# Two gated cross-attention layers, one with a mixture of experts: the order of the block accumulation, the transfers of the stacks and the order of the prologue are changed

### Which function is being tuned?

```python
    x = x + jnp.tanh(g_xattn[0]) * _L0_xattn_ref(_layernorm(x, axis=-1), ctx_2048, ctx_2048, L0_xattn_encoding, L0_xattn_Wq, L0_xattn_bq, L0_xattn_Wk, L0_xattn_bk, L0_xattn_Wv, L0_xattn_bv, L0_xattn_Wm, L0_xattn_bm)
    x = x + jnp.tanh(g_ffn[0]) * _L0_ffn_ref(_layernorm(x, axis=-1), L0_ffn_gate_weight, L0_ffn_gate_up_proj, L0_ffn_down_proj)
    x = x + jnp.tanh(g_xattn[1]) * _L1_xattn_ref(_layernorm(x, axis=-1), ctx_2048, ctx_2048)
    x = x + jnp.tanh(g_ffn[1]) * _L1_ffn_ref(_layernorm(x, axis=-1), L1_ffn_weight1, L1_ffn_weight2, L1_ffn_weight3)

    # _L0_xattn_ref
        scores = jnp.einsum('bdhn,bdhm->bhnm', q, k) / np.float32(np.sqrt(HD))
        prob = jax.nn.softmax(scores, axis=-1)
        x = jnp.einsum('bhnm,bdhm->bdhn', prob, v)
        out = jnp.einsum('oi,bin->bon', Wm, x.reshape(b, d_model, n)) + bm[None, :, None]

    # _L0_ffn_ref, for each of 32 experts
            gu = x @ w_gu.T
            g, u = jnp.split(gu, 2, axis=-1)
            h = jax.nn.silu(g) * u
            return (acc + h @ w_d.T * ce[:, None], None)
```

### What was edited?

`accumulate` is called in step 6, 9, 0 and 3 of a period, behind `weigh` and ahead of the second part of `nf4_step` and of `w_low`; before it was the first thing in step 7, 10, 1 and 4. In the last period pairs 0 to 3 are turned back in steps 7, 8, 10 and 11; before, pairs 0 to 2 in steps 8, 9 and 11, and pair 3 behind the period. The rows of a stack stand two apart, on 96 partitions, and are fetched by six transfers, with the key part repeated by the source's pattern; before, there were nine transfers to 48 adjoining rows. The third `unstack` waits until the first batch's maxima are in `Qst`. `rstd_of` for the last four batches moves ahead of `split_max` of batch 0 and `split` of batch 3.

```diff
-Q_RUNS = ((0, 0, 3), (3, 0, 2), (5, 0, 1))
-K_RUNS = tuple((t, j, 1) for t, (i, j) in enumerate(TERMS))
+RUNS = ((0, 3), (3, 2), (5, 1))
...
-        BACK = {8: (0,), 9: (1,), 11: (2,), None: range(4, B // 2)}
+        BACK = {7: (0,), 8: (1,), 10: (2,), 11: (3,), None: range(4, B // 2)}
...
+                if rb == 2:
+                    sp.wait_ge(max_ready, 16)
                 if rb >= 1:
-                    hold(sp, stack_ready, b * 144)
-                for q, (st, runs) in enumerate(((Qst, Q_RUNS), (Kst, K_RUNS))):
-                    for t, i, n in runs:
-                        rows = slice(L0_HD * t, L0_HD * (t + n))
-                        sp.dma_start(st[rows, slot, :, :].rearrange("p h n -> p (h n)"),
-                                     st_scratch[slot][q, i:i + n].rearrange("i d x -> (i d) x")).then_inc(stack_ready, 16)
+                    hold(sp, stack_ready, b * 96)
+                for t, n in RUNS:
+                    rows = slice(2 * L0_HD * t, 2 * L0_HD * (t + n), 2)
+                    for q, st in enumerate((Qst, Kst)):
+                        part = TERMS[t][q]
+                        if q:
+                            src = st_scratch[slot][q, part].unsqueeze(1).to_broadcast([L0_HD, n, L0_HEADS * D])
+                        else:
+                            src = st_scratch[slot][q, part:part + n].rearrange("i d x -> d i x")
+                        sp.dma_start(st[rows, slot, :, :].rearrange("p h n -> p (h n)"), src).then_inc(stack_ready, 16)
...
             split(pool, nc.gpsimd, 2, 2, copied(6), copied(7))
+            rstd_of(12, 4, 16, 3)
             split_max(0, 0, front_count(MAX_FROM - 1, "dve"))
             split(pool, nc.gpsimd, 3, 3, copied(MAX_FROM + 1), copied(MAX_FROM + 2))
-            rstd_of(12, 4, 16, 3)
...
-                    if i % 3 == 1 and rs >= LAG + 3:
-                        accumulate(*((p, (i - 7) // 3) if i >= 7 else (p - 1, (i + 5) // 3)))
                     if rs >= 3:
                         gate(s, rs)
                     if weight is not None:
                         nf4_step(weight, (rp - 1) * STEPS + i - 1, False)
                     if rs >= 2:
                         weigh(s - 2, rs - 2, p if i >= 2 else p - 1)
+                    if i % 3 == 0 and rs >= LAG + 2:
+                        accumulate(*((p, i // 3 - 2) if i >= 6 else (p - 1, i // 3 + 2)))
...
             accumulate(PERIODS - 1, BLOCKS - 2)
-            add_experts(3)
             for pair in (4, 5):
...
             project_down(PERIODS * STEPS - 4, PERIODS * STEPS - 4)
-            back(3)
             pe.wait_ge(acc_done, ACC_ALL - 2)
```

More of the change, by code:

```diff
@@ L442, in stack @@
                 if rb >= 3:
-                    hold(sp, stack_ready, b * 144 - 288)
+                    hold(sp, stack_ready, b * 96 - 192)
                 if rb >= 1:
@@ L1578, in write_row @@
                 if h == 0:
-                    pe.wait_ge(stack_ready, b * 144 + 144)
+                    pe.wait_ge(stack_ready, b * 96 + 96)
                 free(b0, rb0, n)
```

### Where does the old version spend its time?

The page is one execution under the profiler, slowest core; times in us unless marked ns, Lnnn a source line. Parts: engine busy times, 40 slices in busy tenths (PEclk is TensorE's granted clock), DMA queues, the critical chain, the costliest instruction groups (busy, mean ns, idle before and its releaser), DMA issues.

```text
span 1074.0 us, 18377 instructions
## 1 busy us (share of the span) xinstructions
PE 915.5 (85%) x6039; PEld 662.3 (62%) x6039; DVE 750.6 (70%) x1312; ACT 422.0 (39%) x687; POOL 357.7 (33%) x475
## 2 busy tenths in 40 slices
PE   4589999999867799999999999999953578778997
PEld 3255556565535577777877787778842355555775
DVE  6567887888864658886788668875564488865554
ACT  4055665665554233223322333232213044435453
POOL 7644554554023032222222222222355242413000
PEclk9589999999987899999999999999985699998999
DMA  6523533434103173132322232213017889850001
GB/s 184 101 51 74 98 72 78 92 76 77 32 6 86 32 212 102 57 91 72 98 63 83 78 93 68 59 59 90 1 46 129 93 90 103 91 48 2 21 20 39
DMA packets 76567, 79.74 MB, mean 74 GB/s; under 512 B 20778, under 2 KB 62026, under 8 KB 74970
## 3 DMA queue, kind: packets, MB, share of 16 engines
q1 hardware_dynamic: 72618, 76.47, 34.8%
q10 hardware_dynamic: 3888, 2.49, 1.2%
HBM read 56.02 MB, written 9.73 MB: 61 GB/s over the span
## 4 chain that ended last, share of the span: by engine, by line
PE 66%; DVE 14%; DMA 9%; POOL 4%; issue 4%; SPq 2%; ACT 2%; DVEq 0%; ACTq 0%; POOLq 0%
PE psum L1691 12%; PE psum L1693 12%; PE psum L1692 12%; PE psum L1624 6%; PE psum L1610 4%; PE psum L1974 4%; DMA Qst<-max_rows 4%; DVE row_max L1108 4%; PE psum L1582 3%; DMA Qg<-rows_m 3%; PE psum L1836 2%; DVE acc L1320 2%; PE psum L1839 2%; PE psum L1945 2%; DVE maxg L1449 2%
## 5 line engine op out<-in xcount | busy, mean ns | idle before, releaser
L681 POOL TENSOR_TENSOR hid_lo<-hid,hid_hi 128x512 fp32r<-128x512 f32 x96 | 123.6, 1288 | 336.0 <-ACT hid_hi L938 336.0
L1108 DVE TENSOR_REDUCE row_max<-psum 128x2 f32<-128x512 f32 x256 | 160.0, 684 | 34.7 <-PE psum L1582 34.1
L1691 PE MATMUL psum<-XT_hi,wgu_hi 128*128 128x512 f32 x384 | 155.0, 404 | 0.1
L1693 PE MATMUL psum<-XT_hi,wgu_lo 128*128 128x512 f32 x384 | 150.7, 392 | 0.0
L1692 PE MATMUL psum<-XT_lo,wgu_hi 128*128 128x512 f32 x384 | 150.3, 391 | 0.0
L869 ACT ACTIVATE probs<-psum 128x1024 f32<-128x1024 f32 x128 | 124.3, 1022 | 62.6 <-PE psum L1610 54.0
L946 ACT ACTIVATE silu_g<-psum 128x512 f32<-128x512 f32 x96 | 57.4, 598 | 205.7 <-PE psum L1693 203.4
L1254 DVE TENSOR_TENSOR gated<-psum,silu_g 128x512 f32<-128x512 f32 x96 | 66.1, 688 | 100.8 <-PE psum L1693 82.2
L1582 PE MATMUL psum<-Kst,Qst 96*128 96x256 bf16 x512 | 94.3, 290 | 14.9 <-DMA Kst<-st_scratch 9.7
L1610 PE MATMUL psum<-Qst,Kst 128*128 128x256 bf16 x512 | 81.1, 284 | 20.3 <-DMA Qst<-max_rows 18.2
L1691 PE MATMUL psum<-hid_hi,wd_hi 128*128 128x512 f32 x192 | 77.8, 405 | 15.9 <-DVE acc L1320 15.2
(11 more groups left out here) (279 smaller groups left out, 1682.9 us busy)
## 6 DMA issues: line engine op xcount, KB each, us to landing
share<-comb_scratch SPq DMA_DIRECT2D x64, 192.0 KB, 3.0
share<-comb_scratch SPq DMA_DIRECT2D x64, 128.0 KB, 3.0
st_scratch<-parts SPq DMA_DIRECT2D x16, 384.0 KB, 4.5
Kst<-st_scratch SPq DMA_DIRECT2D x96, 64.0 KB
Qg<-parts_g SPq DMA_DIRECT2D x48, 128.0 KB, 6.3
Kg<-parts_g SPq DMA_DIRECT2D x48, 128.0 KB, 6.8
share<-comb_scratch SPq DMA_DIRECT2D x64, 64.0 KB, 2.6
Qst<-st_scratch SPq DMA_DIRECT2D x16, 192.0 KB
```

The source lines that it names most:

```text
L681: nc.gpsimd.tensor_tensor(hid_lo[:, rs % 3, :], hid[:, rs % 2, :], hid_hi[:, rs % 3, :].bitcast(FP32), ALU.subtract).then_inc(hid_lo_done, 1)
L1108: nc.vector.tensor_reduce(row_max[:, h, :], front_bank(n + h).rearrange("p (t m) -> p t m", t=2), AX.X, ALU.max).then_inc(front_used, 1)
L1691: mm(out_ap, w_hi_ap, m_hi, start=first, stop=False)
L1693: return mm(out_ap, w_lo_ap, m_hi, start=False, stop=final)
```

### How long did it take before?

| what | value |
| --- | --- |
| time, median of 3 runs | 1080.36 us (1073.79 to 1080.75) |
| the profiled execution: time, span | 1075.79 us, 1074.0 us |
| granted TensorE clock over the span | 0.94 |
| busy: PE, DVE, ACT, POOL | 915.5, 750.6, 422.0, 357.7 us |
| 22 to 58 us (prologue): PE, POOL busy; clock | 17.44, 25.36 us; 0.58 |
| 58 to 322 us (first attention): PE, DVE busy; clock | 239.27, 210.57 us; 0.97 |
| 389 to 748 us (experts): PE, DVE busy; clock | 347.38, 268.02 us; 1.00 |

### What was predicted before the run?

TensorE was taken to bound the expert stage; in the prologue ScalarE waited for GpSimd's columns. Terms 12 + 7.8 + 1.2 = 21 us off about 1078 gave 1057 us, range 1047 to 1067.

### What happened to the run time?

New time over old: 0.9741, so faster.

The kernel takes 1050.36 us (median of 4 runs, 1049.38 to 1054.29) beside 1080.55 us before (median of 4 runs, 1073.79 to 1081.41): ratio 0.9741, 95% interval 0.9702 to 0.978, so 24 to 32 us less. The prediction was 1057 us with a range of 1047 to 1067. The profiled execution after took 1054.29 us, span 1052.6 us, granted clock 0.935.

What follows compares the result with a forecast made beforehand.

Steps and rivals of the forecast that it cites:

- the terms for the experts and for the prologue: Expert stage: 12 us saved on TensorE's waits; prologue of the first attention: 7.8 us and 1.2 us saved.
- the term of 12 us: Expert stage: accumulation moved ahead of the quantisation update removes 12 of 15.2 us that TensorE waits in 18 times.
- The last block's wait of 5.1 us: End of the expert stage: TensorE's idle time hangs on the last block, which is not moved; counted 0.
- about 49.3 at the earliest: Prologue: with rstd columns made in GpSimd's idle hole, the first exponential needs only the scores, starting then instead of 57.06.
- the 7.8 us of the first exponential: Prologue: time saved by starting ScalarE's first exponential earlier, once GpSimd makes the last four rstd columns early.
- the term of 1.2 us: Prologue: six transfers land the first stack 2 to 4 us earlier; maxima split at most 1.7 us earlier, 1.2 counted.
- later stacks are not waited for: First attention: the later stacks are fetched batches ahead, so the new transfers count 0 there.
- the way to a slower time: Scattered rows with repeated source transfer slowly, 1.5 us in each of 16 batches, 24 us, about 1084; slower by over 1%: 0.04.

### Why was the prediction right in size and way, and where it missed?

The main cause of the gain is that TensorE no longer waits in the experts for an accumulation that VectorE had put behind other work. With this part of the change alone the kernel took 1063.07 us instead of 1078.97, 15.9 us of the 28 us. This part also turns pairs of batches back one step earlier in the last period. That was not run alone; the stretch in which it acts is 0.6 us shorter with it. The second cause is a prologue in which the first exponential starts sooner, by 10 us in the whole change: with the last layer norm columns made earlier and the third stack's fetch held back, and nothing else changed, it starts 8 us sooner and the kernel took 1068.8 us instead of 1080.12, 11.3 us less. The six transfers to rows two apart gave 1078.11 instead of 1078.97 us, interval of the ratio 0.9974 to 1.0015, which is not told apart from nothing. That the time fell into the range of 1047 to 1067 us is in part luck: the terms for the experts and for the prologue were both too small, and the one for the prologue came true only through two lines of the change that the prediction gave no worth.

**The experts: the mechanism was right, the term of 12 us was too small.** The prediction took the 15.2 us that TensorE's rows showed as idle time for the accumulation and left 3 us for a remainder; a remainder of 3.6 us is there. The first and the last accumulation, one view of `acc` for each of three kernels: the columns and the held fetch with the old experts, the accumulation moved ahead of the low part alone, the whole change once more.

```profile
L1322 DVE TENSOR_TENSOR acc<-psum,acc x64: 671/676/685, 380.4 to 792.5; 128x512 f32<-128x512 f32 x64
```

```profile
L1325 DVE TENSOR_TENSOR acc<-psum,acc x64: 671/676/684, 378.0 to 782.9; 128x512 f32<-128x512 f32 x64
```

```profile
L1325 DVE TENSOR_TENSOR acc<-psum,acc x64: 671/676/685, 377.5 to 774.0; 128x512 f32<-128x512 f32 x64
```

That is 412.1, 404.9 and 396.5 us: 15.6 us in all, 7.2 for the low part (0.7 us a time; the pairs turned back earlier are in this step too) and 8.4 for the quantisation update (1.21 us a time). The reader can see why both count in the kernel before, where they ran one behind the other ahead of the accumulation (timeline of VectorE and of the matmul that waited):

```profile
441.31 1.21 DVE L1371 TENSOR_TENSOR q_value<-q_value,q_step 88x2048 bf16 x1
...
442.45 0.68 DVE L1216 TENSOR_TENSOR wgu_lo<-psum,wgu_hi 128x512 fp32r<-128x512 f32 x1
443.05 1.27 DVE L1320 TENSOR_TENSOR acc<-psum,acc 128x512 f32<-128x512 f32 x2
...
444.37 0.50 PE L1691 MATMUL psum<-hid_hi,wd_hi 128*128 128x512 f32 x1 [0.71 <-DVE acc L1320]
```

The idle time of 0.71 us is not all that the wait cost. The first matmul behind it takes 0.50 us where one in the flow takes 0.39, and its weight load had stood idle for 1.13 us. Matmuls overlap in the rows, so the cost is read from start to start. In the flow they start 0.23 us apart; here it is 1.10 us from the last start (443.27) to this one and 0.34 us to the next (444.71), which makes 0.98 us lost. Over the experts between 389 and 748 us the matmuls' rows name 11.6 us of waits for `acc` and the weight loads' rows 16.2, while three turns of the loop, which is most of that stretch, are 14.6 us longer than after (321.5 and 306.9). Counted from start to start, the 15 waits in these turns come to about 15 us. So the idle time in the matmuls' rows was less than the wait cost.

**The end of the experts: right.** The last block's wait of 5.1 us was counted as unchanged, and it is 5.1 us in the traces before and after.

**The first exponential: the time was right by luck, the step was wrong.** The prediction said that once the columns are early the first exponential needs only the scores, "about 49.3 at the earliest". With the columns alone moved, it started at 53.99 us and the kernel gained 3.1 us, not 7.8. The scores had been late all along: in the kernel before, the third stack's fetch and the maxima's transfer ran side by side, and the first scores waited for the latter (timeline before):

```profile
43.21 1.04 SPq L466 DMA_DIRECT2D Qst<-st_scratch  x3
...
44.29 2.08 SPq L466 DMA_DIRECT2D Kst<-st_scratch  x6
44.44 1.41 ACTq L836 DMA_DIRECT2D Qst<-max_rows  x1
...
52.68 1.04 PE L1610 MATMUL psum<-Qst,Kst 128*128 128x256 bf16 x4 [4.39 <-DMA Qst<-max_rows]
```

From 44.44 to 52.68 us the 24 KB took 8.2 us. In the second to the fifteenth batch the same transfer takes 2.8 to 3.1 us in the changed kernel (and 3.04, 2.85, 2.94 and 2.96 us in four of them before), so only the first was slow. ScalarE was waiting for the columns until 57.06 us anyway, so this wait was hidden behind the other and on no chain. The two lines that hold the third fetch back until the maxima have landed, which the prediction did not count for anything, remove it: the first exponential then started at 49.31 us, the time that the prediction had named. Why the two transfers hinder each other, the runs show only in part: moving one out of the way cuts the other from 8.63 us (columns alone) to 3.05 us (columns and held fetch). The Trainium skill, "DMA: Bandwidth & Descriptors", section "Queues, rings and completion order", says that SyncE and ScalarE each have a row of rings on the same 16 DMA engines, and that an engine alternates between rows packet by packet; the 8.63 against 3.05 us agree with transfers that share engines, but no run here looks into single engines.

The prologue's worth is also larger than the 7.8 us of the first exponential. The copies of the first two batches' maxima, first in the kernel before, then with the columns early and the fetch held:

```profile
44.14 0.26 ACT L834 COPY max_rows<-psum 96x128 bf16<-96x128 bf16 x1 [19.13 <-PE psum L1590]
...
69.76 0.26 ACT L834 COPY max_rows<-psum 96x128 bf16<-96x128 bf16 x1 [1.57 <-PE psum L1590]
```

```profile
44.71 0.26 ACT L836 COPY max_rows<-psum 96x128 bf16<-96x128 bf16 x1 [19.57 <-PE psum L1592]
...
61.41 0.26 ACT L836 COPY max_rows<-psum 96x128 bf16<-96x128 bf16 x1 [1.57 <-PE psum L1592]
```

That is 25.6 and 16.7 us: 8.9 us. Counted from the first copy in the same way, the first exponential is 8.3 us earlier (12.9 and 4.6 us behind it), so 0.6 us more is won behind it. TensorE's clock has a part in that. Busy time by stretch, first of the kernel before around its first exponential, then of the kernel with columns and held fetch:

```profile
50.00:57.00 7.00, 3.60 (x16) 2.25 (x16) 2.41 (x4) 0.00 (x0) 6.38 (x9) 0.60 0.32 72
57.00:63.00 6.00, 4.86 (x35) 2.97 (x36) 2.75 (x5) 4.36 (x5) 0.03 (x1) 0.62 0.13 37
```

```profile
50.00:56.00 6.00, 5.57 (x54) 3.41 (x52) 5.54 (x10) 4.72 (x7) 5.20 (x6) 1.00 0.63 91
```

Before, TensorE was busy for 3.60 of 7 us, and the first 6 us of real work ran at a granted clock of 0.62, mostly at 1.2 GHz; a group of four score matmuls took 1.04 us there and 0.61 us later. Without the gap the same work is granted 1.00, 2.4 GHz.

**The transfers: the term of 1.2 us is not contradicted, and its reason was half seen.** The prediction expected the first stack 2 to 4 us earlier and only 1.2 us of it to count, since GpSimd is busy until 40.5 us. The stack came 2 us earlier (first row matmul at 29.85 us instead of 31.81), but VectorE stops it first: it is making statistics until 31.0 us after the change, and starts the row maxima at 31.00 us, 1.45 us earlier than before. GpSimd, which the prediction took for the limit, starts to split them 1.4 us earlier (40.82 instead of 42.20 us). In the run with the transfers alone this bought 1.9 us at the first exponential and 0.7 us one batch later, and the kernel's time moved by 0.9 us, with an interval from 2.8 us less to 1.6 us more. That later stacks are not waited for was right: the pitch between batches is 16.4 to 16.6 us up to batch 10 with either transfers. So the way to a slower time, 1.5 us for each of 16 batches, did not come about; its 24 us on top of 1057 would in any case give 1081 us, not 1084.

**The sum: 21 us predicted, 28 us measured.** By the traces it is 15.6 us from the experts and 8.9 us from columns and held fetch, and up to 1.5 us from the transfers, 25 to 26 us. The rest of 2 to 3 us is not located: it is within the intervals of the parts (11.3 us measured for the prologue, interval 9.0 to 14.0, where the trace has 8.9). The one trace of the kernel before is of an execution of 1075.79 us, near the lower end of its 1073.79 to 1083.9 us in all runs, so the two traces differ by 21.4 us only; 1.6 of that shows between the last two accumulations, 10.4 us apart in it and 12.0 in every other trace with the old experts.

### What carries over to other kernels?

Where one engine waits for a short operation of another, look at what its order puts ahead of that operation. Work that nobody waits for yet (here a quantisation step and a low part of later weights) belongs behind it: moving the 0.7 us piece and the 1.2 us piece was worth about the same here. Read the cost of such a wait from start to start of the matmuls. Idle time on a chain may hide a second wait that ended earlier, so before a wait is removed, ask of each of the other operands when it would have been there: here a 24 KB transfer that was 5 us late beside a bulk fetch not needed for another batch. Here the bulk transfer had slack, and holding it until the small urgent one had landed cost nothing that shows. What is left is that small transfer itself: in the changed kernel it lies on the chain of waits once in each batch, 40 us in 14 batches between 60 and 290 us.

### What was not expected of the hardware?

A 24 KB transfer issued from ScalarE takes 3.05 us alone and 8.2 to 8.6 us beside a 768 KB fetch issued from SyncE within 2.5 us ahead of it. The first matmul behind a wait of 0.7 us has a duration of 0.50 us where the same matmul in the flow has 0.39, so its row shows less idle time (0.71 us) than the wait costs (0.98 us from start to start). What of the 2 us that the first stack came earlier is due to fewer transfers, and what to rows on twice as many partitions, was not tried.
